# A transformer layer's planned instruction order: scores of two tiles in a row, later loads of constants and feed-forward weights, new durations in the planner

## The edit

The planner's durations and signal times are replaced by others (the loads begin at 6.0 us and run at 300 KB per us, the round trip of the normalizers waits for the loads, the feed-forward weights are counted as 450 KB each). Scores run 4 instead of 3 tiles ahead, and in the first three query groups (1536 queries) they are put two tiles in a row. The loads of the constants wait for the first chunk of activations (cst) or for the last block of query weights (wsb, biasb). The feed-forward weights wait, beside the query projections of chunk 1, for the norm of the last head pair of group 0. VectorE's preparation of the normalizers' constants moves from its start to the first invert. In the planner, the second residual is put only behind the bias.

```diff
--- before.py
+++ after.py
@@ -30,14 +30,17 @@
 INV127 = 1.0 / 127.0
 
 NU = 6
-LOOK = 3
+LOOK = 4
 NB = 6
-SIGNAL_US = 0.08
-DRAIN_US = 0.25
-UNIT_US = 0.2133
-FORM_US = 0.1
+SIGNAL_US = 0.1
+DRAIN_US = 0.3
+UNIT_US = 0.219
+FORM_US = 0.11
+FIRST_US = 6.0
+LOAD_KB_US = 300.0
 POST_UNITS = [0, 138, 138, 138, 69]
 AHEAD = 6
+TWO_UNTIL = 3
 QRING = 8
 NX1 = 4
 WRING = 7
@@ -106,7 +109,7 @@
     at = {}
     pe = {"now": 0.0, "form": None}
     seq = [0]
-    dma = {"free": 4.0}
+    dma = {"free": FIRST_US}
 
     def put(line, ready, us, urgency, name, then=None):
         seq[0] += 1
@@ -169,8 +172,12 @@
 
     def land(name, t, kb):
         t = max(t + 1.4, dma["free"])
-        dma["free"] = t + kb / 310.0
+        dma["free"] = t + kb / LOAD_KB_US
         at[name] = dma["free"] + 0.6
+
+    def hop(t, us):
+
+        return max(t, dma["free"]) + us
 
     def evac(n, ready):
 
@@ -198,16 +205,24 @@
                     return
             put("vector", wait, 0.7, 1, (w + "_v",) + of, then)
         elif kind == "V":
-            put("vector", ready, 0.9, 1, ("values",) + of, freed)
+            put("vector", ready, 0.72, 1, ("values",) + of, freed)
         elif kind == "S":
-            put("vector", ready, 1.1, 1, ("sums",) + of, freed)
+            put("vector", ready, 1.4, 1, ("sums",) + of, freed)
         elif kind == "A":
             put("vector", ready, 0.8, 1, ("resid1",) + of, lambda t: (freed(t), resid1(*of, t)))
         elif kind == "T":
             put("scalar", ready, 1.05, 1 if of[0] < NT - 2 else 0, ("integers",) + of, freed)
-            put("vector", ready, 1.3, 4, ("bias",) + of)
+            put("vector", ready, 1.3, 2, ("bias",) + of)
         else:
-            put("vector", ready, 1.6, 1, ("resid2",) + of, lambda t: (freed(t), resid2(*of, t)))
+            def go():
+                if ("bias", of[0]) not in at:
+                    return False
+                put("vector", max(ready, at[("bias", of[0])]), 1.6, 1, ("resid2",) + of,
+                    lambda t: (freed(t), resid2(*of, t)))
+                return True
+
+            if not go():
+                waiting.append(go)
 
     class Job:
 
@@ -357,9 +372,9 @@
     main += [load(("w", "Q", j), 512) for j in range(NP)]
     main += [load(("x", 2, i), 512) for i in range(4)]
     wo_after = [("K", 1, p) for p in range(NP)]
-    wf_after = [("Q", 1, p) for p in range(NP)]
+    wf_after = [("Q", 1, p) for p in range(NP)] + [("norm", NP - 1)]
     main += [load(("wo", h, i), 512, *wo_after) for i in range(4) for h in range(2)]
-    main += [load(("wf", h, i), 128, *wf_after) for i in range(4) for h in range(2)]
+    main += [load(("wf", h, i), 450, *wf_after) for i in range(4) for h in range(2)]
     main += [load(("x", 3, i), 512, ("A", 3, 0), ("A", 3, 1)) for i in range(4)]
     tiles_in = [load(("xl", t), 512, ("norm", t + 2) if t < NX1 else ("stored", t - NX1)) for t in range(NT)]
     ring_order = [j.name for ph in by_phase for j in ph if j.name[0] in "KQ" and j.name[1] >= 2]
@@ -425,9 +440,9 @@
 
         def squared(t):
             if diag:
-                put("vector", t, 0.55, 0, ("mask", s))
-
-        put("scalar", max(ready, at.get(("zsums", s - NU), 0.0)), 0.2 + cols * 2 * 0.00078, 0,
+                put("vector", t, 0.65 if cols > 256 else 0.42, 0, ("mask", s))
+
+        put("scalar", max(ready, at.get(("zsums", s - NU), 0.0)), 0.15 + cols * 2 * 0.00078, 0,
             ("square", s), squared)
         catch_up()
 
@@ -495,14 +510,14 @@
 
         def gather(t):
             put("sync", t, 0.5, 0, ("gather", kk),
-                lambda t: put("vector", t + 1.9, 0.55, 0 if g == LAST else 2, ("invert", kk),
-                              lambda t: put("sync", t, 2.2, 1, ("spread", kk), spread)))
+                lambda t: put("vector", hop(t, 2.2), 0.7, 0 if g == LAST else 2, ("invert", kk),
+                              lambda t: put("sync", t, hop(t, 2.1) - t, 1, ("spread", kk), spread)))
 
         def normed(t):
             at[("norm", kk)] = t
 
         def spread(t):
-            t = max(t + 2.6, at[("spill_a", kk)])
+            t = max(hop(t, 3.3), at[("spill_a", kk)])
             if g < 2:
                 put("gpsimd", t, 1.4, 0, ("norm_g", kk), normed)
             else:
@@ -549,9 +564,9 @@
 
     def moments1(a, b, ready):
         u = 0 if a >= NT - 2 else 2
-        put("vector", ready, 1.3, u, ("moments1", a, b),
+        put("vector", ready, 1.75, u, ("moments1", a, b),
             lambda t: put("scalar", t, 0.35, 0, ("root1", a, b),
-                          lambda t: put("vector", t, 1.5, u, ("scales", a, b),
+                          lambda t: put("vector", t, 1.9, u, ("scales", a, b),
                                         lambda t: [quantize(k, t) for k in range(a, b)])))
 
     quant = {"next": 0, "ready": {}}
@@ -586,9 +601,9 @@
 
     def moments2(a, b, ready):
         u = 0 if a >= NT - 2 else 2
-        put("vector", ready, 0.9, u, ("moments2", a, b),
+        put("vector", ready, 1.1, u, ("moments2", a, b),
             lambda t: put("scalar", t, 0.35, 0, ("root2", a, b),
-                          lambda t: put("vector", t, 0.3 + 0.95 * (b - a), u + 1, ("final", a, b),
+                          lambda t: put("vector", t, 0.3 + 0.8 * (b - a), u + 1, ("final", a, b),
                                         lambda t: [put("sync", t, 0.6, 2, ("store", k), stored(k))
                                                    for k in range(a, b)])))
 
@@ -643,9 +658,13 @@
                     break
 
         while s_next < len(tiles) and s_next <= h + LOOK:
-            until(lambda: score_ready(s_next), prefer)
-            emit_scores(s_next)
-            s_next += 1
+            by = 2 if tiles[s_next][0] < TWO_UNTIL else 1
+            if h + LOOK - s_next < by - 1:
+                break
+            until(lambda: all(score_ready(s) for s in range(s_next, s_next + by)), prefer)
+            for s in range(s_next, s_next + by):
+                emit_scores(s)
+            s_next += by
         pace(done_steps + 0.5)
         until(lambda: output_ready(h), prefer)
         emit_outputs(h)
@@ -878,7 +897,9 @@
 
     def sync_program(sync):
         lane = Lane(sync)
+        lane.wait_ge(s_x[0][3], 16)
         sync.dma_start(cst[:, :], d_cst).then_inc(s_cst, 16)
+        lane.wait_ge(s_wq[NP - 1], 16)
         sync.dma_start(wsb[:, :], d_wsb).then_inc(s_wsb, 16)
         sync.dma_start(biasb[:, :], d_biasb).then_inc(s_biasb, 16)
         for item in o.sync:
@@ -938,6 +959,7 @@
                 load_w2(wo, d_wo, *of, s_wo)
             elif kind == "wf":
                 lane.wait_ge(s_filled, max(filled("Q", 1, p) for p in range(NP)))
+                norm_wait(lane, NP - 1)
                 load_w2(wf, d_wf, *of, s_wf)
             elif kind == "ring":
                 which, c, j = of
@@ -1309,8 +1331,6 @@
 
         vector.memset(consts[:, 1:2], EPS_LN)
         vector.memset(junk[:, 0:1], 0.0).then_inc(s_const, 1)
-        vector.wait_ge(s_cst, 16)
-        vector.tensor_scalar(consts[0:64, 2:7], cst[0:64, 1216:1221], EPS_Z, None, ALU.add).then_inc(s_zconst, 1)
 
         def keys(c, p):
             bk = own("K", c, p)
@@ -1356,6 +1376,10 @@
 
         def invert(kk):
             b, w, g = o.buffer[kk][0], width(kk) // 32, kk // NP
+            if nth["invert", kk] == 1:
+                lane.wait_ge(s_cst, 16)
+                vector.tensor_scalar(consts[0:64, 2:7], cst[0:64, 1216:1221], EPS_Z, None,
+                                     ALU.add).then_inc(s_zconst, 1)
             lane.wait_ge(s_zg[b], 16 * z_in[kk])
             lane.wait_ge(s_zconst, 1)
             zc = consts[0:64, 2 + g: 3 + g]
```

## The program it belongs to

```python
def attention(x, Wq, Wk, Wv, Wo):                 # 16 heads of 64
    q, k, v = proj(Wq) * 64 ** (-0.5), proj(Wk), proj(Wv)
    s = jnp.einsum('bhqd,bhkd->bhqk', q, k)
    attn = 1.0 + s + 0.5 * s * s
    attn = jnp.where(causal, attn, 0.0)
    o = jnp.einsum('bhqk,bhkd->bhqd', attn, v)
    z = jnp.sum(attn, axis=-1, keepdims=True) + EPS
    y = (o / z).transpose(0, 2, 1, 3).reshape(b, t, dim)
    return y @ Wo.T

def feed_forward(x, weight_q, weight_scale, bias):
    x_scale = jnp.maximum(jnp.max(jnp.abs(x), -1, keepdims=True), EPS) / 127.0
    x_q = jnp.clip(jnp.round(x / x_scale), -128, 127).astype(jnp.int8)
    acc = x_q @ weight_q.T                         # int8 weights, int32 sums
    return acc * x_scale * weight_scale[None, :] + bias

x = L0_attn_hidden_states                          # (8, 2048, 1024) f32
x = layernorm(x + attention(x, ...))
x = layernorm(x + feed_forward(x, ...))
```

## The kernel as it stood

| what | value |
|---|---|
| time, median of 3 | 621.59 us (619.32 to 623.85) |
| profiled execution: its own time; span of its slowest core | 623.8 us; 622.3 us |
| spans of the 8 cores | 610.1 to 622.3 us |
| busy: TensorE, ScalarE, VectorE, GpSimd | 553.1, 357.1, 327.9, 76.3 us |
| TensorE busy in 0 to 15.5 us, 15.5 to 31 us | 0.82, 13.95 us |
| TensorE busy in 31 to 93 us | 60.55 us |
| TensorE busy in 93 to 186 us | 78.9 us, granted clock 0.83 to 0.94 |
| TensorE busy in 186 to 373 us | 186.4 us, granted clock 1.00 |
| TensorE busy in 373 to 560 us | 178.4 us |
| TensorE busy in 575 to 622.3 us | 20.0 us |
| share of the chain that ended last: TensorE, DMA, VectorE | 52%, 28%, 8% |

### Its profile

How to read it: one execution, slowest core, us unless ns; L and a number is a source line. 1 busy time by engine, 2 the same in 40 slices (tenths; PEclk the granted TensorE clock), 3 DMA queues, 4 the chain that set the end, 5 groups by cost and what they waited for, 6 DMA issues and landing times.

```text
span 622.3 us, 15009 instructions; the slowest of 8 cores (610.1 to 622.3 us)
## 1 busy us (share of the span) xinstructions
PE 553.1 (89%) x5436; PEld 239.6 (39%) x5436; DVE 327.9 (53%) x735; ACT 357.1 (57%) x450; POOL 76.3 (12%) x124
## 2 busy tenths in 40 slices
PE   0999997998699999999999999999999799999524
PEld 0456632433244444433333333344444344343212
DVE  0113434742286556754665554764667645664376
ACT  0110062553266556676777677777878788989112
POOL 9412000224111012212010000000000000000000
PEclk9999998998699999999999999999999899999858
DMA  8999992237532045828240131004001401300201
GB/s 155 154 154 160 162 152 52 70 104 148 125 54 52 20 154 69 149 47 198 53 69 20 47 127 36 20 3 154 20 18 43 116 17 44 122 18 13 86 0 68
DMA packets 32136, 50.93 MB, mean 82 GB/s; under 512 B 11200, under 2 KB 13248, under 8 KB 32064
## 3 DMA queue, kind: packets, MB, share of 16 engines
q0 software_dynamic: 14976, 31.46, 28.7%
q1 hardware_dynamic: 17088, 18.51, 9.7%
HBM read 61.13 MB, written 8.52 MB: 112 GB/s over the span
## 4 chain that ended last, share of the span: by engine, by line
PE 52%; DMA 28%; DVE 8%; issue 5%; SPq 3%; POOL 1%; ACT 1%; DVEq 0%; ACTq 0%; POOLq 0%
PE fb L1029 28%; PE ps L1126 8%; DMA zscr<-rz 8%; DMA zg<-rzb 8%; DMA rzb<-zscr 8%; PE ob L1157 5%; DMA slot<-xT 5%; PE zb L1187 4%; PE ps L1029 3%; SPq L898 2%; ACT u L1244 1%; PE zb L1029 1%; PE fb L1098 1%; PE ob L1029 1%; DVE stat L1386 1%
## 5 line engine op out<-in xcount | busy, mean ns | idle before, releaser
L1244 ACT ACTIVATE u<-ps 128x1024 f16<-128x1024 f32 (+2 forms) x288 | 276.3, 977 | 153.3 <-PE ps L1126 152.0
L1126 PE MATMUL ps<-qT,kT 64*128 64x256 f16 (+3 forms) x864 | 110.3, 307 | 4.2 <-ACT u L1244 4.0
L1157 PE MATMUL ob<-u,vx 128*64 128x256 f16 (+3 forms) x864 | 109.8, 307 | 4.0 <-DVE u L1346 4.0
L1029 PE MATMUL fb<-wo_sb,slot 128*64 128x512 f16 x480 | 75.0, 396 | 12.3 <-POOL slot L964 6.1
L1029 PE MATMUL fb<-slot,wr 128*64 128x512 f16 x512 | 78.6, 391 | 0.7 <-DVE qT L1322 0.7
L1029 PE MATMUL fb<-wf_sb,xqT 128*64 128x512 f16 x480 | 70.0, 384 | 0.0
L1029 PE MATMUL fb<-wv_sb,slot 128*64 128x512 f16 x416 | 61.4, 390 | 4.8 <-DVE vx L1327 4.8
L1126 PEld LDWEIGHTS ps<-qT,kT 64*128 64x128 f16 x864 | 30.5, 94 | 84.7 <-issue 83.7
L1187 PE MATMUL zb<-u,cst_sb 128*1 128x256 f16 (+3 forms) x864 | 61.4, 301 | 0.5 <-DVE rzb L1355 0.5
L1157 PEld LDWEIGHTS ob<-u,vx 128*64 128x64 f16 x864 | 43.4, 110 | 44.0 <-issue 20.6
L1346 DVE SCALAR_TENSOR_TENSOR u<-u,cst_sb 128x256 f16<-128x256 f16 (+1 forms) x88 | 48.5, 560 | 15.0 <-ACT u L1244 14.4
(11 more groups left out here) (125 smaller groups left out, 548.6 us busy)
## 6 DMA issues: line engine op xcount, KB each, us to landing
x<-x_tok POOLq DMA_DIRECT2D x16, 512.0 KB, 4.9
out<-x SPq DMA_DIRECT2D x16, 512.0 KB, 3.6
rzb<-zscr SPq DMA_DIRECT2D x48, 128.0 KB, 3.0
slot<-xT POOLq DMA_DIRECT2D x16, 256.0 KB, 22.8
wr<-wk POOLq DMA_DIRECT2D x16, 256.0 KB, 8.4
wr<-wq POOLq DMA_DIRECT2D x16, 256.0 KB, 4.4
wk_sb<-wk POOLq DMA_DIRECT2D x8, 256.0 KB, 19.2
wv_sb<-wv POOLq DMA_DIRECT2D x8, 256.0 KB, 36.8
```

The source lines that it names most:

```text
L1029: m = tensor.matmul(bk[r:r + 64, :], src[:, at + r: at + r + 64], moving, start=start, stop=stop, tile_position=(0, r))
L1126: m = tensor.matmul(pt[:, ab * 512 + col: ab * 512 + col + w], kT[r:r + 64, p * T + kt * 128: p * T + (kt + 1) * 128], qT[r:r + 64, at + q ...
L1157: m = tensor.matmul(ob[r:r + 64, qo:qo + w], vx[:, at:at + 64], u[:, ab * 512 + col: ab * 512 + col + w], start=False, stop=(i == n - 1 an ...
L1244: scalar.activation(dst, src, AF.Square, bias=RSQRT2, scale=RSQRT2).then_inc(s_square, 1)
```

## A guess before measuring

The prediction took TensorE to bound the middle of the kernel. Its terms: 621.6 - 13.7 - 1 (pairs) - 4 (constants) - 3 (feed-forward weights) + 2 (squares and reordering) = 602 us, range 593 to 613.

## Measured

Faster: a run takes 5.0% less time than it did.

The kernel after takes 591.23 us (median of 4 runs, 587.96 to 592.42), against 621.47 us for the kernel before (median of the 4 runs of this comparison); the ratio to the kernel before is 0.9504, 95% interval 0.9452 to 0.9557, so it is 4.4 to 5.5% faster. In some executions the cores of one die show a lower granted clock and the time is longer; the medians here are of all runs, the ratios of the undisturbed runs alone.

A forecast was written before the change was run, and what follows sets the result against it.

The forecast's parts named there:

- Scores in pairs: TensorE, first three query groups: 84 pairs save 0.19 us each; 13.7 us in groups two and three, 1 us in the first.
- for the squares: Paired scores: each pair needs both squares done before it starts, so ScalarE waits a little; 1 us given back.
- the step that failed: Planner's order of the work: reordering was counted as a loss of 1 us.
- Late constants: Start of the kernel: two thirds of the hardware queue's 6 us lay before loads TensorE needs; 4 us back.
- Late feed-forward weights: TensorE's 6.1 us wait for the normalized slot: loading these weights after the group's last norm shortens it by about 3 us.
- The tail: End of the kernel, about 27 us of idle TensorE: its chain stays as it is, gain 0.

## Afterwards

### Why the gain was larger than forecast: the planner's round trip of the normalizers, not the pairs alone

**The main cause.** Two parts of the change that need each other made most of the 30.2 us. Scores in pairs take about 16 us of form switches off TensorE. And with the new planned duration of the normalizers' round trip VectorE stands less in front of small gather DMAs while evictions that TensorE needs wait behind them; this the forecast did not have. With this duration alone put back, and pairs, late loads and all other durations kept, the kernel took 618.52 us, 0.9991 of the time before (0.9959 to 1.0023): all of the gain was gone. Averaged over the cores, TensorE's waits for evictions of projections were 6.3 us before, 1.2 us after and 18.8 us in that kernel. The order of VectorE is fixed by the planner, which took the gather of the row sums to last 1.9 us. While weights are loaded it lasts longer: in the profile before, the first gather was issued at 85.3 us and VectorE waited 7.03 us, to 94.86 us; the eviction of a value projection stood behind it, TensorE waited 3.58 us for a PSUM bank, and its granted clock over the next 3.4 us was 0.55 of 2.4 GHz. With the new duration the planner puts other VectorE work first: the first invert runs at 97.5 us and waits for nothing. Cores spent 17.5 us at half clock ahead of the tail before, 5.1 us after and 29.5 us with the old duration put back; half of the 12.4 us less, 6 us, is an estimate of the most that the clock gave back.

What is not shown: with that duration the planner also placed a fifth of TensorE's work elsewhere in the order, and no run moved the inverts alone. And the round trip is the largest part by taking parts out (27.3 us, against 10.0 us for the pairs), not by adding them: on the kernel before with pairs it brought 10 to 13 us (611.47 us with it, 624.39 us without), and the step from there to the kernel after, 20.2 us, belongs to the later loads and the other new durations, which without it brought next to nothing (618.52 us with them and the pairs, 624.39 us with the pairs alone; ratios 0.9991 and 1.0009).

The Trainium skill, page "DMA: Bandwidth & Descriptors", section "Issuing engines are not separate DMA queues", says that DMAs started by ScalarE, SyncE or GpSimd "ultimately run on the same 16 DMA engines and interleave with each other". This trace agrees: a 4 KB gather from the SyncE queue took over 9 us beside loads from the GpSimd queue, and 2.0 and 2.2 us later without them. The Trainium skill, page "TensorE: Matmul & The Clock Gate", section "Architectural detail: the array is 16× 32×32, not 1× 128×128", calls the queues of ScalarE and VectorE strict FIFO (first in, first out). This trace agrees: the eviction started at 95.36 us, right behind the invert (94.86 us) and its reciprocal (95.19 us), and that turned a late gather into a late eviction.

**Scores in pairs: the price was right, the gain depended on the rest.** I had forecast that a pair saves one change of form each way, 0.19 us, on 84 pairs, and counted 14.7 us of it. In the trace the switch time of TensorE in groups 1 to 3 fell by 15.9 us between the kernel after with single scores and the kernel after, 0.19 us per pair. In time, though, pairs brought 10.0 us in the finished kernel (601.24 us without them) and nothing on the old planner durations (ratio 1.0009), since a TensorE that is through its work earlier only reaches the next stalled eviction earlier: there group 2 grew by 6.7 us, with a VectorE stall of 10.07 us at one gather. In the finished kernel, waits over 0.35 us grew by 5.6 us as the switches fell. I had put 1 us against this, for the squares; TensorE's waits for squares grew by 1.7 us only, and the rest stood ahead of other work. The Trainium skill, page "TensorEngine Tiling (Array Packing)", section "Key Properties", says that changing the tiling mode drains TensorE; the trace agrees in that each change of form took about 0.1 us, against 0.01 us from one score tile to the next.

**New durations: the step that failed.** The forecast took the planner's new durations for a reordering that costs 1 us, and had no term for the stalls that they remove. Put alone on the kernel before, with scores singly and all loads as before, they brought 611.65 us, ratio 0.9833 (0.9776 to 0.9890), a gain of 10 to 12 us. The profile before had the sign, in 60 to 190 us (VectorE's waits for gathers, then TensorE's for evicted values; total, times, longest us):

```profile
DVE zg L1363 <- DMA zg<-rzb: 30.5, 8, 7.2
PE fb L1029 <- DVE vx L1327: 4.8, 2, 3.6
```

I had read the second and left it out of the sum. (This is the slowest core; averaged over the cores VectorE's waits were 24.9 us.)

**Late constants.** Forecast 4 us, for constants that load ahead of what TensorE needs first. The first matmul came 5.2 us earlier and the first output 3.0 us earlier. On the kernel before, late constants alone did not move the time (1.0022, 0.9973 to 1.0072): on the six cores at the usual clock the first output came 2.2 us earlier and group 1 took 4.6 us longer, with longer waits of VectorE for gathers (32.6 us against 24.8). With the constants loaded early again the kernel after took 594.31 us, about 3.1 us more, with an interval that just reaches that of the kernel after. The mechanism was right, and the gain shows only where the first group does not lose it again.

**Late feed-forward weights.** Forecast 3 us out of a 6.1 us wait of TensorE for its first normalized input. With these weights loaded early again the kernel after took 594.13 us, 2.9 us more (5.7 us by the ratios), and the wait at the first output projection went from 3.0 to 5.4 us on average. The direction and the price held. But the 6.1 us were those of the slowest core: averaged over the cores the wait was 3.8 us before and 3.0 us after, 0.8 us less.

**The tail.** Forecast 0; it went from 47.3 to 48.7 us. Group 5 gained 4.6 us that I had not forecast; it has 2.3 us less of matmul work, most of which moved to earlier stages, and shorter waits. Which of the new durations did that was not separated.

**The sum.** The forecast added the parts. They do not add here: from the kernel before, pairs alone are worth 0 and late constants alone 0, the new durations alone 1.7%, and pairs with the round trip 1.6%; from the kernel after, taking away the round trip costs 27.3 us, pairs 10.0, late weights 2.9 and late constants about 3.1, together 43 us of a gain of 30. The pairs and the late constants were lost again where a stall behind them took up the time. What look-ahead 4 is worth by itself, and how the remaining new durations share in the gain, stays open.

### What to carry to other kernels

Where a fixed order of an engine holds work that waits for a DMA, look up how long that DMA takes beside the loads that run at the same time, and what stands behind the wait: an eviction behind it became a stall of TensorE here, 3.58 us, and then a stretch with the clock at 0.55. Sum the waits of an engine that is "off the path" (VectorE was 53% busy here) before calling its order neutral. A saving on the bottleneck engine is worth its size only if the next wait does not take it back, so forecast such a change together with the stalls around it, and test a part by taking it out of the finished kernel as well as by adding it to the old one.

### What was not expected of the hardware

A gather of 4 KB, issued when 80.6% of the DMA engines' time went to the software queue's loads, took over 9 us from issue to the invert that it released; two later gathers of the same size, with no load of that queue under way, took 2.0 and 2.2 us to their inverts (107.4 to 109.4, 113.0 to 115.2 us, same core), though other small transfers kept the DMA engines 46% and 41% busy. In the kernel after with the old round trip, after TensorE had stood still for 7.1 us its granted clock was 0.50 over the next 2.4 us, the level of 1.2 GHz, with the engine busy all along; in the kernel before, after a wait of 3.58 us, it was 0.55 over 3.4 us. In the second case the lower clock cost an estimated 1.5 us (3.4 us x 0.45) beyond the 3.58 us waited.
